# A graph attention kernel: prologue and batch 0 in another order on all engines, fillers in TensorE's waits, and a normalisation with two tensors

## Chip, cores and metric

One core of one Trainium2 chip. The time is device microseconds for the whole program, lower is better.

## The reference

Eight batches of 1024 nodes with 128 features, an adjacency matrix of 1024 x 1024 integers per batch, a weight matrix W (128 x 128) and a vector a of 2 x 128. In short:

```
h  = relu(layernorm(x))                      # over the 128 features
Wh = h @ W.T;  si = Wh @ a1;  sj = Wh @ a2
e  = leaky_relu(si[:, None] + sj[None, :], 0.2)
p  = softmax(where(adj > 0, e, -9e15), axis=-1)
out = x + elu(p @ Wh)
```

## The kernel before

Everything is fp32 but the edge masks. A batch has eight tiles of 128 nodes. The softmax is never formed row by row: exp(leaky_relu(si + sj)) is the larger of two products of exponentials, so that a tile of weights is `min(max(g_row, q), edges)`, one VectorE operation over 128 x 1024, where g_row (PSUM) holds a factor of each target node on all partitions, q is a factor of the source node and edges is 0 or very large. The products of these weights with v (Wh and a column of ones, scaled by exp(sj - m)) give numerator and denominator. A tiny multiple of the sum over all nodes (tiny_row) is added, for rows without edges.

The steps of a batch n, with the names that the prediction uses:

- VectorE: `row_statistics(n)` (mean and variance), GpSimd: `reciprocal_deviation`, VectorE: `normalise(n, half)`, eight operations of 128 x 128 into xn.
- TensorE: `fill_hT(n, half)` transposes xn, four tiles a half; ScalarE: `drain_hT` takes it with relu into hT and sums it, `widen_hsum` spreads the sum.
- TensorE: `fill_wh(n, 0..2)` multiplies by W.T and the score columns u (16 instructions, 3 + 3 + 2 tiles); before, the last fill also has the product for the sum row. ScalarE: `drain_wh`, then `exp_factors` (g_col, q_col), and `drain_sum` into tiny_row.
- VectorE: `score_maxima` (sjmax). TensorE: `fill_m` transposes it. VectorE: `score_shift` (minus_m). ScalarE: `exp_shifted` (b_col). GpSimd: `scale_rows` (v).
- TensorE: `fill_g` writes g_row, eight transposes, only after all eight edge_weights of the batch before.
- ScalarE: `mark_edges(n, c)` turns two tiles of the adjacency matrix (1 MB) into edges. VectorE: `edge_weights(n, jt)`, eight a batch. TensorE: `sum_source(n, jt)`, 16 instructions for each jt up to 5, `finish_tiles(n)` for jt 6 and 7.
- The outputs of batch n - 1 (copy_bank, division on GpSimd, elu, residual) run beside batch n.

An fp32 product is two instructions, a transpose one. Every engine has its order written out by hand, with counting semaphores; an engine that waits holds all that is behind in its order. All loads are issued by SyncE in one order: x of batch 0 in two halves, the parameters, tile 0 of the adjacency matrix, x(1), tile 1, chunks 1 to 3 of batch 0, chunk 0 of batch 1, x(2), the other chunks of batch 1. At the start TensorE runs fillers (`warm(count)`, products of the identity that nobody reads), and `u` is made of the product a (`a_product`, W with a).

VectorE's order in a batch n is: edge_weights 0, 1, (copy_bank 0), 2, (copy_bank 1, 2, denominators), row_statistics(n+2), edge_weights 3, 4, normalise(n+2, 0), edge_weights 5, score_maxima(n+1), normalise(n+2, 1), score_shift(n+1), edge_weights 6, 7, elu(n-1).

Of the kernel before, what the change touches and what calls it, by code (L numbers as in the profile page):

```python
# [14 lines left out]
def graph_attention_kernel(nc, x, adj, adj_turned, params, out):  # L15
# [20 lines left out]
    DRAINS = 5  # L36
# [8 lines left out]
    with ctx:  # L45
# [55 lines left out]
        m_filled, wh_ready = sem("m_filled"), sem("wh_ready")  # L101
# [71 lines left out]
        @block.sync  # L173
        def _(sp):
            def load_x(n):
                sp.dma_start(tiles(xs[:, n]), x[n]).then_inc(x_loaded[n], 16)

            def load_adj(n, c):
                slot = CHUNKS * (n % 2) + c
                wait(sp, edges_ready, CHUNKS * (n - 2) + c + 1)  # L180
                sp.dma_start(adj_cols[:, slot], adj_turned[n, :, 2 * c:2 * c + 2]).then_inc(adj_loaded[slot], 16)

            def store(n):
                sp.wait_ge(res_ready, n + 1)
                sp.dma_start(out[n], tiles(res[:, :])).then_inc(stored, 16)

            sp.dma_start(tiles(xs[:, 0, 0:HN]), x[0, :, 0:HT]).then_inc(x_head_loaded, 16)
            sp.dma_start(tiles(xs[:, 0, HN:N]), x[0, :, HT:TILES]).then_inc(x_loaded[0], 16)
            sp.dma_start(w_all[:, :], params).then_inc(w_loaded, 16)
            sp.dma_start(adj_cols[:, 0, 0:1], adj_turned[0, :, 0:1]).then_inc(adj_head_loaded, 16)  # L190
            load_x(1)
            sp.dma_start(adj_cols[:, 0, 1:2], adj_turned[0, :, 1:2]).then_inc(adj_loaded[0], 16)
            for c in range(1, CHUNKS):
                load_adj(0, c)
            load_adj(1, 0)
            load_x(2)
            for c in range(1, CHUNKS):
                load_adj(1, c)
            for n in range(BATCHES):
                if n + 3 < BATCHES:  # L200
                    load_x(n + 3)
                if n + 2 < BATCHES:
                    for c in range(CHUNKS):
                        load_adj(n + 2, c)
                if n > 0:
                    store(n - 1)
            for k, i in enumerate(LAST_ORDER):
                cols = slice(i * D, (i + 1) * D)
                sp.wait_ge(last_res, k + 1)
                sp.dma_start(out[LAST, :, i], last[:, cols]).then_inc(last_stored[i], 16)  # L210

            def general_tile(n, r, t):
                sp.dma_start(gen_adj, adj_t[bass.ds(n, 1), :, t:t + 1, :].rearrange("o p t j -> p (o t j)")
                             ).then_inc(gen_adj_loaded, 16)
                sp.wait_ge(gen_res_ready, r + 1)
                sp.dma_start(out[bass.ds(n, 1), :, t:t + 1, :].rearrange("o p t d -> p (o t d)"), gen_res
                             ).then_inc(gen_stored, 16)

            def general_end():
                sp.wait_ge(gen_stored, 16 * BATCHES * TILES)  # L220

            general_path(sp, None, general_tile, general_end)
            sp.wait_ge(stored, 16 * LAST)
            for i in range(TILES):
                sp.wait_ge(last_stored[i], 16)
# [59 lines left out]
        def _(act):  # L285
# [20 lines left out]
            def drain_sum(n):  # L306
                t0, t1 = WH_FILLS[-1]
                o = (t1 - t0) * UW + 2
                wait(act, num_copied, len(BANKS) * (n - 1))
                nc.scalar.activation(tiny_row[:, n % 2, 0:D], prep[(1 + len(WH_FILLS)) % 3][:, o:o + D], ACT.Copy, scale=TINY  # L310
                                     ).then_inc(drained, 1)
# [31 lines left out]
            drain_hT(0, 0)  # L343
            act.wait_ge(adj_head_loaded, 16)
            nc.scalar.activation(edges[:, 0], adj_cols[:, 0, 0], ACT.Relu, scale=LARGE).then_inc(head_marked, 1)
            drain_hT(0, 1)
            drain_wh(0, 0)
            widen_hsum(0)
            drain_wh(0, 1)
            drain_wh(0, 2)  # L350
            exp_factors(0)
            drain_sum(0)
            exp_shifted(0)
            act.wait_ge(adj_loaded[0], 16)
            nc.scalar.activation(edges[:, 1], adj_cols[:, 0, 1], ACT.Relu, scale=LARGE).then_inc(edges_ready, 1)
            prepare(1)
            mark_edges(0, 1)
            mark_edges(0, 2)
            for i in range(len(WH_FILLS)):
                drain_wh(1, i)  # L360
            drain_sum(1)
            mark_edges(0, 3)
            for n in range(BATCHES):
                if n < LAST:
# [4 lines left out]
                    if n > 0:  # L369
                        for i in range(len(WH_FILLS)):  # L370
                            drain_wh(n + 1, i)
                        drain_sum(n + 1)
                    exp_factors(n + 1)
                if n > 0:
                    exp_of_negative_part(n - 1)
                if n < LAST:
                    exp_shifted(n + 1)
                    mark_edges(n + 1, 2)
                    mark_edges(n + 1, 3)
# [38 lines left out]
        def _(dve):  # L418
# [17 lines left out]
            def normalise(n, half):  # L436
                for t in range(half * HT, (half + 1) * HT):
                    done = nc.vector.tensor_scalar(xn[:, t * D:(t + 1) * D], x_of(n, t, t + 1),  # L438
                                                   stats[:, n % 2, t, 1:2], rstd[:, t:t + 1], ALU.subtract, ALU.mult)
# [52 lines left out]
            normalise(0, 0)  # L492
            dve.wait_ge(rstd_ready, 2)
            normalise(0, 1)
            dve.wait_ge(a_product, 1)
            nc.vector.tensor_copy(u[:, 0:2], acc[0][:, 0:2]).then_inc(u_ready, 1)
            row_statistics(1)
            dve.wait_ge(rstd_ready, 3)
            xn_free(1)
            normalise(1, 0)  # L500
            score_maxima(0)
            normalise(1, 1)
            score_shift(0)
            for n in range(BATCHES):
                edge_weights(n, 0)
                edge_weights(n, 1)
                if n > 0:
                    copy_bank(n - 1, 0)
                edge_weights(n, 2)
                if n > 0:  # L510
# [45 lines left out]
            dve.wait_ge(y_ready, LAST)  # L556
            for k, i in enumerate(LAST_ORDER):
# [49 lines left out]
        def _(pe):  # L607
            def fill_hT(n, half):
                pe.wait_ge(xn_ready, 2 * n + half + 1)
                wait(pe, drained, DRAINS * (n - 1) + 4 + half)  # L610
# [5 lines left out]
            def fill_wh(n, i):  # L616
                t0, t1 = WH_FILLS[i]
                bank = prep[(2 + i) % 3]
                if i == 0:
                    wait(pe, m_ready, n)  # L620
# [4 lines left out]
                if t1 == TILES:  # L625
                    pe.wait_ge(hsum_ready, n + 1)
                    last = nc.tensor.matmul(bank[:, (t1 - t0) * UW:(t1 - t0 + 1) * UW], hsum_wide[:, :], u[:, :],  # L627
                                            start=True, stop=True)
                last.then_inc(prep_filled, 1)

            def fill_m(n):
                pe.wait_ge(sjmax_ready, n + 1)
                pe.wait_ge(drained, DRAINS * n + 3)
# [51 lines left out]
            warm(5)  # L685
            pe.wait_ge(w_loaded, 16)
            nc.tensor.matmul(acc[0][:, 0:2], w_rows[:, :], a_cols[:, :], start=True, stop=True).then_inc(a_product, 1)
            warm(6)
            fill_hT(0, 0)
            fill_hT(0, 1)  # L690
# [4 lines left out]
            fill_g(0)  # L695
            for n in range(LAST):
                fill_hT(n + 1, 0)
                fill_hT(n + 1, 1)
                sum_source(n, 0)
                sum_source(n, 1)  # L700
                for i in range(len(WH_FILLS)):
                    fill_wh(n + 1, i)
                sum_source(n, 2)
                sum_source(n, 3)
                fill_m(n + 1)
                sum_source(n, 4)
                sum_source(n, 5)
# [67 lines left out]
```

## Time and profile before

| | |
|---|---|
| median of 3 runs | 170.37 us (170.01 to 170.47) |
| profiled execution, its own time | 170.28 us |
| its span, first to last instruction | 168.5 us |
| busy: TensorE, VectorE, ScalarE, GpSimd | 92%, 84%, 64%, 37% of the span |
| mean granted clock of TensorE | 0.988 |

The rows of the profile come from that one execution; its time is 1.8 us above its span. PE is TensorE's matmul, PEld its weight load, DVE VectorE, ACT ScalarE, POOL GpSimd, SPq SyncE's queue. An entry in brackets is the idle time ahead of an instruction, with what ended it.

### The profile page before, as it was taken

The page shows a single profiled execution, that of the slowest core. Times are in us where ns is not written, and L with a number is a line of the kernel's source. Part 1 is how long each engine was busy: PE and PEld are TensorE (multiplying, and loading weights), DVE is VectorE, ACT ScalarE, POOL GpSimd, SP SyncE. Part 2 cuts the span into 40 slices and gives each one's busy share as a digit, 9 for nine tenths or more (in the row PEclk, how much of TensorE's full clock was granted, in tenths as well). Part 3 has the DMA queues.
Part 4 walks back from the last instruction along what each step waited for, and adds up shares of the span by engine and source line. Part 5 has one row for each costly group of instructions (what it writes and reads, how often), then busy time and mean ns, then how long its engine had stood idle before and what let it go on. Part 6 is the DMA issues. An engine that isn't in the chain of part 4 may idle for free.

```text
span 168.5 us, 3361 instructions
## 1 busy us (share of the span) xinstructions
PE 154.3 (92%) x1329; PEld 152.0 (90%) x1329; DVE 142.3 (84%) x264; ACT 108.1 (64%) x161; POOL 63.1 (37%) x50
## 2 busy tenths in 40 slices
PE   5688996999999999999999999999999999999920
PEld 5677996999999999999999999999999999899920
DVE  1756499799998999899989999899989538999980
ACT  3066999955965698486875597459748877050560
POOL 2431330405345164608062524525453116143441
PEclk9999999999999999999999999999999999999995
DMA  5999999999972999099925996299503000300321
GB/s 156 372 427 424 426 416 417 417 418 421 417 319 99 356 428 375 12 309 422 428 89 187 383 424 259 109 350 420 247 0 124 4 0 2 124 4 0 140 82 41
DMA packets 8371, 42.33 MB, mean 251 GB/s; under 512 B 928, under 2 KB 2080, under 8 KB 4384
## 3 DMA queue, kind: packets, MB, share of 16 engines
q1 hardware_dynamic: 8352, 42.08, 62.5%
q8 instruction: 12, 0.20, 0.5%
q14 instruction: 7, 0.06, 0.1%
HBM read 37.88 MB, written 4.19 MB: 250 GB/s over the span
## 4 chain that ended last, share of the span: by engine, by line
PE 71%; DVE 16%; ACT 4%; DMA 2%; issue 2%; SPq 0%; POOLq 0%; POOL 0%
PE acc L646 53%; DVE weights L464 7%; PE prep L623 7%; PE g_row L641 4%; PE prep L612 4%; DMA w_all<-in_params 2%; DVE y L543 2%; PE acc L681 2%; ACT hT L288 1%; DVE xn L438 1%; DVE num L539 1%; ACT edges L327 1%; PE prep L627 1%; DVE hT L549 1%; DVE stats L422 1%
## 5 line engine op out<-in xcount | busy, mean ns | idle before, releaser
L646 PE MATMUL acc<-v,weights 128*128 128x129 f32 x1024 | 119.7, 275 | 0.9 <-DVE weights L464 0.5
L646 PEld LDWEIGHTS acc<-v,weights 128*128 128x128 f32 x1024 | 117.0, 192 | 1.7 <-DVE weights L464 0.7
L464 DVE SCALAR_TENSOR_TENSOR weights<-g_row,q_col,edges 128x1024 f32<-128x1024 f32 x64 | 79.4, 1275 | 7.3 <-PE g_row L641 5.0
L327 ACT ACTIVATE edges<-adj_cols 128x2048 bf16<-128x2048 int32 x31 | 58.8, 1906 | 25.5 <-DVE weights L464 25.5
L236 POOL TENSOR_TENSOR v<-wh,b_col 128x1032 f32<-128x1032 f32 (+2 forms) x9 | 15.4, 1720 | 36.9 <-ACT b_col L321 36.9
L231 POOL TENSOR_TENSOR rstd<-var,neg_half 128x8 f32<-128x8 f32 (+1 forms) x9 | 13.5, 1503 | 40.0 <-DVE var L427 40.0
L438 DVE TENSOR_SCALAR xn<-xs,stats,rstd 128x128 f32<-128x128 f32 x64 | 22.8, 418 | 2.1 <-POOL rstd L231 2.1
L248 POOL TENSOR_TENSOR res<-ey,xs 128x1024 f32<-128x1024 f32 x7 | 16.5, 2356 | 12.8 <-DVE ey L483 12.8
L623 PE MATMUL prep<-w_all,hT 128*128 128x130 f32 x128 | 15.9, 276 | 0.5 <-ACT hT L288 0.5
L623 PEld LDWEIGHTS prep<-w_all,hT 128*128 128x128 f32 x128 | 15.0, 191 | 1.1 <-ACT hT L288 0.7
L242 POOL TENSOR_TENSOR y<-num,rden 128x1024 f32<-128x1024 f32 x7 | 13.3, 1897 | 7.0 <-DVE rden L479 7.0
L422 DVE BATCH_NORM_STATS2 stats<-xs 128x6 f32<-128x256 f32 x32 | 11.3, 414 | 4.0 <-DMA xs<-in_x 4.0
L288 ACT ACTIVATE hT<-prep 128x512 f32<-128x512 f32 x16 | 9.3, 584 | 7.8 <-PE prep L612 7.8
L332 ACT ACTIVATE ey<-y 128x1024 f32<-128x1024 f32 x7 | 7.4, 1058 | 7.0 <-POOL y L242 7.0
L303 ACT ACTIVATE wh<-prep 128x390 f32<-128x390 f32 (+1 forms) x24 | 9.6, 453 | 1.1 <-PE prep L623 0.7
L473 DVE TENSOR_TENSOR num<-acc,tiny_row 128x387 f32<-128x387 f32 (+1 forms) x21 | 10.1, 509 | 0.0
L612 PE MATMUL prep<-ident,xn 128*128 128x128 f32 x64 | 9.2, 291 | 0.0
L483 DVE SCALAR_TENSOR_TENSOR ey<-ey,y 128x1024 f32<-128x1024 f32 x7 | 8.5, 1214 | 0.0
L641 PE MATMUL g_row<-ident,g_col 128*128 128x128 f32 x64 | 8.4, 274 | 0.0
L612 PEld LDWEIGHTS prep<-ident,xn 128*128 128x128 f32 x64 | 8.1, 153 | 0.0
L334 ACT ACTIVATE ey<-ey 128x1024 f32<-128x1024 f32 x7 | 7.4, 1058 | 0.2
L641 PEld LDWEIGHTS g_row<-ident,g_col 128*128 128x128 f32 x64 | 7.1, 137 | 0.1
(46 smaller groups left out, 67.8 us busy)
## 6 DMA issues: line engine op xcount, KB each, us to landing
adj_cols<-in_adj_turned SPq DMA_DIRECT2D x31, 1024.0 KB, 12.6
xs<-in_x SPq DMA_DIRECT2D x7, 512.0 KB, 5.7
out<-res SPq DMA_DIRECT2D x7, 512.0 KB, 3.0
adj_cols<-in_adj_turned SPq DMA_DIRECT2D x2, 512.0 KB, 6.0
xs<-in_x SPq DMA_DIRECT2D x2, 256.0 KB, 2.9
out<-xn SPq DMA_DIRECT2D x8, 64.0 KB, 1.6
w_all<-in_params SPq DMA_DIRECT2D x1, 129.0 KB, 4.1
```

What stands on the lines that cost most here:

```text
L231: nc.gpsimd.tensor_tensor(rstd[:, t0:t1], var[:, t0:t1], neg_half[:, t0:t1], ALU.pow).then_inc(rstd_ready, 1)
L236: nc.gpsimd.tensor_tensor(v[:, n % 2, t0:t1], wh[:, n % 2, t0:t1, 2:2 + NW], b_col[:, t0:t1].unsqueeze(2).to_broadcast([P, t1 - t0, NW]), ...
L242: nc.gpsimd.tensor_tensor(tiles(y[:, :]), num[:, :, 0:D], spread(rden[:, :], TILES), ALU.mult).then_inc(y_ready, 1)
L248: nc.gpsimd.tensor_tensor(res[:, :], ey[:, :], xs[:, n], ALU.add).then_inc(res_ready, 1)
L327: nc.scalar.activation(edges[:, 2 * c:2 * c + 2], adj_cols[:, slot], ACT.Relu, scale=LARGE).then_inc(edges_ready, 1)
L422: last = nc.vector.bn_stats(stats[:, par, 2 * q:2 * q + 2].rearrange("p r s -> p (r s)"), pair)
L438: done = nc.vector.tensor_scalar(xn[:, t * D:(t + 1) * D], x_of(n, t, t + 1), stats[:, n % 2, t, 1:2], rstd[:, t:t + 1], ALU.subtract, ALU ...
L464: nc.vector.scalar_tensor_tensor(weights[:, jt], g_row[:, :], q_col[:, n % 2, jt:jt + 1], edges[:, jt], ALU.max, ALU.min).then_inc(weighte ...
L612: last = nc.tensor.transpose(prep[half][:, t * P:(t + 1) * P], xn[:, (half * HT + t) * D:(half * HT + t + 1) * D], ident[:, :])
L623: last = nc.tensor.matmul(bank[:, (t - t0) * UW:(t - t0 + 1) * UW], hT[:, t * P:(t + 1) * P], u[:, :], start=True, stop=True)
L641: last = nc.tensor.transpose(g_row[:, t * P:(t + 1) * P], g_col[:, t:t + 1].to_broadcast([P, P]), ident[:, :])
L646: return nc.tensor.matmul(bank_of(i), weights[:, jt, i * P:(i + 1) * P], v[:, n % 2, jt], start=jt == 0 and i % 3 == 0, stop=jt == TILES - ...
```

## The change

SyncE issues x(1) ahead of tile 0 of the adjacency matrix. On ScalarE the first marks of edges come behind exp_factors(0), all of batch 0's marks ahead of prepare(1), exp_factors right behind drain_wh, and drain_sum behind exp_shifted, with a semaphore of its own. The product for the sum row moves from fill_wh into fill_m, ahead of the wait for sjmax. On VectorE, batch 0 alone, u is copied between the halves of normalise(0), and the halves of normalise(1) lie ahead of and behind edge_weights(0, 2), each after the wait that it had. On TensorE the fillers are 10, 3, 2 and 4 (before 5 and 6), and batch 0 has an order of its own. The normalisation is scalar_tensor_tensor with the reciprocal deviation as a broadcast second tensor, where it was tensor_scalar with two per-partition scalars.

```diff
-    DRAINS = 5
+    DRAINS = 4
...
             sp.dma_start(w_all[:, :], params).then_inc(w_loaded, 16)
+            load_x(1)
             sp.dma_start(adj_cols[:, 0, 0:1], adj_turned[0, :, 0:1]).then_inc(adj_head_loaded, 16)
-            load_x(1)
...
             def drain_sum(n):
-                t0, t1 = WH_FILLS[-1]
-                o = (t1 - t0) * UW + 2
+                act.wait_ge(m_ready, n + 1)
                 wait(act, num_copied, len(BANKS) * (n - 1))
-                nc.scalar.activation(tiny_row[:, n % 2, 0:D], prep[(1 + len(WH_FILLS)) % 3][:, o:o + D], ACT.Copy, scale=TINY
-                                     ).then_inc(drained, 1)
+                nc.scalar.activation(tiny_row[:, n % 2, 0:D], prep[2][:, P + 2:P + UW], ACT.Copy, scale=TINY
+                                     ).then_inc(sum_drained, 1)
...
             drain_hT(0, 0)
+            drain_hT(0, 1)
+            widen_hsum(0)
+            for i in range(len(WH_FILLS)):
+                drain_wh(0, i)
+            exp_factors(0)
             act.wait_ge(adj_head_loaded, 16)
             nc.scalar.activation(edges[:, 0], adj_cols[:, 0, 0], ACT.Relu, scale=LARGE).then_inc(head_marked, 1)
-            drain_hT(0, 1)
-            drain_wh(0, 0)
-            widen_hsum(0)
-            drain_wh(0, 1)
-            drain_wh(0, 2)
-            exp_factors(0)
-            drain_sum(0)
             exp_shifted(0)
             act.wait_ge(adj_loaded[0], 16)
             nc.scalar.activation(edges[:, 1], adj_cols[:, 0, 1], ACT.Relu, scale=LARGE).then_inc(edges_ready, 1)
+            mark_edges(0, 1)
+            drain_sum(0)
+            mark_edges(0, 2)
+            mark_edges(0, 3)
             prepare(1)
-            mark_edges(0, 1)
-            mark_edges(0, 2)
             for i in range(len(WH_FILLS)):
                 drain_wh(1, i)
-            drain_sum(1)
-            mark_edges(0, 3)
+            exp_factors(1)
...
                     if n > 0:
                         for i in range(len(WH_FILLS)):
                             drain_wh(n + 1, i)
-                        drain_sum(n + 1)
-                    exp_factors(n + 1)
+                        exp_factors(n + 1)
                 if n > 0:
                     exp_of_negative_part(n - 1)
                 if n < LAST:
                     exp_shifted(n + 1)
+                    drain_sum(n + 1)
...
-                    done = nc.vector.tensor_scalar(xn[:, t * D:(t + 1) * D], x_of(n, t, t + 1),
-                                                   stats[:, n % 2, t, 1:2], rstd[:, t:t + 1], ALU.subtract, ALU.mult)
+                    done = nc.vector.scalar_tensor_tensor(xn[:, t * D:(t + 1) * D], x_of(n, t, t + 1),
+                                                          stats[:, n % 2, t, 1:2], rstd[:, t:t + 1].to_broadcast([P, D]),
+                                                          ALU.subtract, ALU.mult)
...
             normalise(0, 0)
+            dve.wait_ge(a_product, 1)
+            nc.vector.tensor_copy(u[:, 0:2], acc[0][:, 0:2]).then_inc(u_ready, 1)
             dve.wait_ge(rstd_ready, 2)
             normalise(0, 1)
-            dve.wait_ge(a_product, 1)
-            nc.vector.tensor_copy(u[:, 0:2], acc[0][:, 0:2]).then_inc(u_ready, 1)
             row_statistics(1)
-            dve.wait_ge(rstd_ready, 3)
-            xn_free(1)
-            normalise(1, 0)
             score_maxima(0)
-            normalise(1, 1)
             score_shift(0)
             for n in range(BATCHES):
                 edge_weights(n, 0)
                 edge_weights(n, 1)
+                if n == 0:
+                    dve.wait_ge(rstd_ready, 3)
+                    xn_free(1)
+                    normalise(1, 0)
                 if n > 0:
                     copy_bank(n - 1, 0)
                 edge_weights(n, 2)
+                if n == 0:
+                    normalise(1, 1)
...
             dve.wait_ge(y_ready, LAST)
+            dve.wait_ge(sum_drained, BATCHES)
...
             def fill_hT(n, half):
                 pe.wait_ge(xn_ready, 2 * n + half + 1)
-                wait(pe, drained, DRAINS * (n - 1) + 4 + half)
+                wait(pe, wh_ready if half else drained, n if half else DRAINS * n)
...
                 if i == 0:
-                    wait(pe, m_ready, n)
+                    wait(pe, sum_drained, n)
...
-                if t1 == TILES:
-                    pe.wait_ge(hsum_ready, n + 1)
-                    last = nc.tensor.matmul(bank[:, (t1 - t0) * UW:(t1 - t0 + 1) * UW], hsum_wide[:, :], u[:, :],
-                                            start=True, stop=True)
...
             def fill_m(n):
+                pe.wait_ge(drained, DRAINS * n + 3)
+                pe.wait_ge(hsum_ready, n + 1)
+                nc.tensor.matmul(prep[2][:, P:P + UW], hsum_wide[:, :], u[:, :], start=True, stop=True)
                 pe.wait_ge(sjmax_ready, n + 1)
-                pe.wait_ge(drained, DRAINS * n + 3)
...
-            warm(5)
+            warm(10)
             pe.wait_ge(w_loaded, 16)
             nc.tensor.matmul(acc[0][:, 0:2], w_rows[:, :], a_cols[:, :], start=True, stop=True).then_inc(a_product, 1)
-            warm(6)
+            warm(3)
             fill_hT(0, 0)
+            warm(2)
             fill_hT(0, 1)
...
             fill_m(0)
             fill_g(0)
+            warm(4)
             for n in range(LAST):
-                fill_hT(n + 1, 0)
-                fill_hT(n + 1, 1)
+                if n > 0:
+                    fill_hT(n + 1, 0)
+                    fill_hT(n + 1, 1)
                 sum_source(n, 0)
                 sum_source(n, 1)
+                if n == 0:
+                    sum_source(n, 2)
+                    fill_hT(n + 1, 0)
+                    fill_hT(n + 1, 1)
+                    sum_source(n, 3)
                 for i in range(len(WH_FILLS)):
                     fill_wh(n + 1, i)
-                sum_source(n, 2)
-                sum_source(n, 3)
-                fill_m(n + 1)
+                if n > 0:
+                    sum_source(n, 2)
+                    sum_source(n, 3)
+                    fill_m(n + 1)
                 sum_source(n, 4)
+                if n == 0:
+                    fill_m(n + 1)
                 sum_source(n, 5)
                 fill_g(n + 1)
                 finish_tiles(n)
```

## Rows read from the trace of the kernel before

**Rows 1.** The page, parts 1 and 2: busy us (share), and GB/s in 40 slices.

```profile
PE 154.3 (92%) x1329; PEld 152.0 (90%) x1329; DVE 142.3 (84%) x264; ACT 108.1 (64%) x161; POOL 63.1 (37%) x50
...
GB/s 156 372 427 424 426 416 417 417 418 421 417 319 99 356 428 375 12 309 422 428 89 187 383 424 259 109 350 420 247 0 124 4 0 2 124 4 0 140 82 41
```

**Rows 2.** The chain of waits: start us, us, what.

```profile
28.57 3.57 PE acc L646 x32
...
142.10 0.04 DVE weights L464
```

**Rows 3.** Timeline of VectorE, a middle batch: start us, us, engine, line.

```profile
101.33 0.29 DVE L453 TENSOR_REDUCE minus_m<-prep 128x1 f32<-128x128 f32 x1 [0.15 <-PE prep L634]
...
105.77 2.48 DVE L464 SCALAR_TENSOR_TENSOR weights<-g_row,q_col,edges 128x1024 f32<-128x1024 f32 x2 [0.64 <-PE g_row L641]
```

**Rows 4.** Timeline of all engines, 0 to 21 us.

```profile
1.59 2.50 PE L681 MATMUL acc<-ident 128*128 128x128 f32 x10 [1.59 <-POOL ident L256]
...
5.67 2.14 DVE L438 TENSOR_SCALAR xn<-xs,stats,rstd 128x128 f32<-128x128 f32 x8 [0.34 <-POOL rstd L231]
...
5.85 0.59 PE L687 MATMUL acc<-w_all 128*128 128x2 f32 x2 [1.75 <-DMA w_all<-in_params]
...
6.30 2.91 PE L681 MATMUL acc<-ident 128*128 128x128 f32 x12
...
9.00 1.91 PE L612 MATMUL prep<-ident,xn 128*128 128x128 f32 x8
...
10.68 1.05 ACT L345 ACTIVATE edges<-adj_cols 128x1024 bf16<-128x1024 int32 x1
...
11.63 0.59 ACT L288 ACTIVATE hT<-prep 128x512 f32<-128x512 f32 x1
...
15.92 2.58 DVE L464 SCALAR_TENSOR_TENSOR weights<-g_row,q_col,edges 128x1024 f32<-128x1024 f32 x2
...
17.26 3.84 PE L646 MATMUL acc<-v,weights 128*128 128x129 f32 x32 [0.51 <-DVE weights L464]
```

**Rows 5.** Timeline of VectorE and TensorE, the end of batch 0.

```profile
21.89 1.43 DVE L422 BATCH_NORM_STATS2 stats<-xs 128x6 f32<-128x256 f32 x4
...
23.43 2.47 DVE L464 SCALAR_TENSOR_TENSOR weights<-g_row,q_col,edges 128x1024 f32<-128x1024 f32 x2
...
29.22 0.28 DVE L453 TENSOR_REDUCE minus_m<-prep 128x1 f32<-128x128 f32 x1
...
29.42 2.46 DVE L464 SCALAR_TENSOR_TENSOR weights<-g_row,q_col,edges 128x1024 f32<-128x1024 f32 x2
...
32.03 1.06 PE L641 MATMUL g_row<-ident,g_col 128*128 128x128 f32 x8
```

**Rows 6.** The load of x(2), the one of L176 issued after 6.0 us.

```profile
L176 SPq DMA_DIRECT2D xs<-in_x x1: 450/450/450, 6.1 to 6.1; - x1
...
DMA to landing us min/median/max: 15.3/15.3/15.3
```

**Rows 7.** Windows: stretch, us, busy us (instructions) of each engine, clock, DMA share.

```profile
26.83:28.25 1.42, 0.00 (x0) 0.00 (x1) 1.42 (x5) 1.42 (x2) 0.00 (x0) 1.00 1.02 415
...
160.00:162.00 2.00, 1.19 (x11) 1.00 (x9) 1.85 (x9) 1.39 (x5) 1.05 (x3) 1.00 0.26 74
...
164.00:165.00 1.00, 0.00 (x0) 0.00 (x0) 0.28 (x1) 0.00 (x0) 0.45 (x1) 0.69 0.30 89
```

**Rows 8.** Groups of instructions by line: count, busy us, mean ns, idle before.

```profile
L464 DVE SCALAR_TENSOR_TENSOR weights<-g_row,q_col,edges 128x1024 f32<-128x1024 f32 x64 | 79.4, 1275 | 7.3 <-PE g_row L641 5.0 <-ACT edges L327 2.2
L438 DVE TENSOR_SCALAR xn<-xs,stats,rstd 128x128 f32<-128x128 f32 x64 | 22.8, 418 | 2.1 <-POOL rstd L231 2.1
...
L483 DVE SCALAR_TENSOR_TENSOR ey<-ey,y 128x1024 f32<-128x1024 f32 x7 | 8.5, 1214 | 0.0
...
L549 DVE SCALAR_TENSOR_TENSOR hT<-hT,y 128x128 f32<-128x128 f32 x8 | 2.3, 287 | 0.5 <-ACT hT L385 0.5
```

More of the change, by code:

```diff
@@ L100, in graph_attention_kernel @@
         prep_filled, drained, hsum_ready = sem("prep_filled"), sem("drained"), sem("hsum_ready")
-        m_filled, wh_ready = sem("m_filled"), sem("wh_ready")
+        m_filled, wh_ready, sum_drained = sem("m_filled"), sem("wh_ready"), sem("sum_drained")
         sjmax_ready, m_ready = sem("sjmax_ready"), sem("m_ready")
```

## The prediction

> **What bounds the kernel now.** I read the busy shares first [rows 1]: TensorE is busy for 154.3 of 168.5 us and VectorE for 142.3. Such shares are averages over stages, so the next view is the chain of waits [rows 2]. From 28.57 us, right behind the transpose of the maxima, it stays on TensorE without a gap until g_row of the last batch is written, and from 142.10 it runs along VectorE to the end. So every microsecond that fill_g(1), at 32.0, moves, moves the end, as long as two things hold: TensorE's work in later batches is the same, and VectorE keeps its small reserve. The reserve is in [rows 3]: in a middle batch VectorE waits 0.15 us before minus_m and 0.64 us for g_row, 0.8 us a batch together. The timeline of the start [rows 4] shows where TensorE isn't full: fillers and fill_hT(0) run at the slow spacing until 10.9 us (9.00 + 1.91), and its first product starts at 17.26. The timeline of batch 0's end [rows 5] shows what comes last there: row_statistics(2) at 21.89, edge_weights(0,3) and (0,4), normalise and (0,5), then minus_m and edge_weights(0,6) and (0,7). The last question is when x of batch 2 is there, which nobody waits for now: issued at 6.1 us, landed 15.3 us later, at 21.4 [rows 6].
>
> **The prologue (gain, and how much).** A filler is two instructions; 12 instructions lie between 6.30 and 9.00, (9.00 - 6.30)/12 = 0.22 us each, and eight transposes up to 10.91 keep (1.91 - 0.4)/7 = 0.21; high level 3.57/32 = 0.11 us, from the products of the chain [rows 2, 4]. After the change ten fillers (20 instructions at 0.21 from 1.59) end at 5.9, beside the landing of w_all (5.8, the start of L687), so they cost nothing. The product a takes 0.45 (5.85 to 6.30), three fillers 1.3 at the slow spacing: fill_hT(0,0) starts at 7.6 and not at 9.00. With four transposes (0.85), four filler instructions (0.85) and four transposes (0.85), plus 0.2 for the last to end, hT's second half can be drained at 10.4 at the low level. If the clock rises during the fillers (before, the spacing stayed slow until 10.9, 5.1 us after TensorE took up work at 5.85; from 1.59 that would be 6.7) it is 8.9. Before it was 11.63, behind mark of tile 0 (1.05 us on ScalarE), which the change puts after exp_factors. From that drain to the first edge_weights it is 15.92 - 11.63 = 4.3 us [rows 4]; the sum product (0.22) leaves it, so 4.05. The moved mark (1.05) now runs beside fill_m(0) and fill_g(0) (nine transposes, 9 x 0.11 + 0.2 = 1.2 us) and is about covered; uncovered it would cost at most 1.05. The four fillers behind fill_g(0), 8 x 0.11 = 0.9, end before edge_weights(0,0) is done (1.27 after g_row). So edge_weights(0,0) starts at s = 13.0 to 14.4 where it was 15.92: a gain of 1.5 to 2.9 us up to here.
>
> **The new order of batch 0.** VectorE now does edge_weights 0 and 1 (2.47), normalise(1,0) (1.1), edge_weights 2 (1.2), normalise(1,1) (1.1), then row_statistics(2): it gets there at s + 5.9 = 18.9 to 20.3. Edges 2 and 3 come from chunk 1. Tile 0's mark ends at about s; behind it come exp_shifted (0.3), tile 1's mark (1.0) and chunk 1's (twice a one-tile mark less its fixed part, 1.9): s + 3.2, before s + 3.6, where they are used. Chunk 1 lands in time: 425 GB/s [rows 1] is 2.5 us for 1 MB and 1.2 for x, three chunks and x follow it up to 21.4, so it is there at 12.7. But x of batch 2 lands at 21.4. The order in which SyncE issues is changed only ahead of it (x(1) before the first adjacency tile); the bytes in front are the same and the rate stays at 416 to 428 GB/s from slice 3 on [rows 1], so the queue is full, and I keep 21.4. **VectorE idles 1.1 to 2.5 us there, and edge_weights 3 stand behind that wait**. From there, by the rows of the same stretch [rows 5]: 21.42, row statistics and variance up to edge_weights(0,3) 23.43 - 21.89 = 1.54, edge_weights(0,3) 1.27, so 24.24; TensorE follows 0.07 later, 24.3. Now TensorE's new order sum_source(0,3), fill_wh(1), sum_source(0,4): 3 x 1.79 (3.57/2), 29.68 (a transpose or product starts 0.11 after the one before and ends some 0.27 after its own start: fill_g's eight take 1.06 = 7 x 0.11 + 0.27). fill_m(1) with the sum product in it, 0.22 + 0.11, end of the result 0.16: 30.17. score_shift was the step that came right after the transpose; now VectorE waits for it: minus_m to edge_weights(0,6) 0.2 (29.22 to 29.42) and 0.04 of signal, 30.41. edge_weights 6 and 7: 2.46, 32.87. fill_g(1) must wait for edge_weights 7 (it overwrites g_row): 32.94. TensorE itself would be free at 30.01 + 1.79 = 31.8. Before, fill_g(1)'s first transpose started at 32.03 [rows 5]. That is 0.9 us later, and two restarts of TensorE after idle cost about 0.1 each against a full pipe (two product groups after a wait took 3.84 [rows 4], in a full pipe 3.57 + 0.16 = 3.73); one of them is on the path for certain. Sum: +0.9 to +1.1, I take **+1.0**. Bounds: x(2) could land 0.3 to either side, and restarts 0 to 0.2: +0.5 to +1.4.
>
> The cost is thus of order: before, TensorE idled 1.43 ahead of fill_m(1) (26.83 to 28.25, [rows 7]) but VectorE's edge_weights 6 and 7 were done at 29.42 + 2.46 = 31.88, just in time. Before, fill_wh(1) came ahead of sum_source(0,2) and fill_m(1) ahead of sum_source(0,4). Now fill_wh(1) comes after sum_source(0,3), and fill_m(1) one group later, so VectorE's last two products come a microsecond late.
>
> **Normalisation.** TENSOR_SCALAR of 128x128 takes 0.34 us and is followed after (2.14 - 0.34)/7 = 0.26 [rows 4, 8]. The nearest row to the new form is L549, SCALAR_TENSOR_TENSOR of the same size, 0.287, its follower 0.2 after its start; a pointer scalar may add 0.06 (L464 against L483, 1275 and 1214 ns). So 0.21 to 0.27: between -0.2 and +0.05 us for four. No normalise lies on the sum above. Over all 64 the mean is 418 ns, 0.08 above that, 0.6 us a batch, so some are held up; with the new form this may go, but it would only lengthen VectorE's waits. To hurt, eight of them must cost 0.8 us more than now, over 0.1 each, which no row suggests.
>
> **Other moves.** drain_sum after m_ready (about 0.3 on ScalarE), exp_factors ahead of exp_of_negative_part, sum product in fill_m: the same operations, TensorE's work per middle batch unchanged, and ScalarE's slack there hides it (busy 64% of the span). In batch 1, mark(1,0) and (1,1) now stand between exp_factors(1) (28.9 by the sum above) and exp_shifted(1), so scale_rows(1) ends at about 34.9; its first reader starts behind finish_tiles(0), at about 37.5, so it is hidden. If this cover were gone it would cost what is over. The added wait for sum_drained at the end finds it long done.
>
> **The gap and TensorE's clock.** TensorE has sum_source 0 to 2 and fill_hT(1) done at s + 1.34 + 5.37 + 0.87 = s + 7.6, 20.6 to 22.0, and then idles until 24.3: 2.3 to 3.7 us. At the kernel's end TensorE stops at about 161.2 (1.19 us busy from 160) and the row from 164 to 165 has clock 0.69: it fell at about 164.4, after 3.2 us of idle [rows 7]. The 1.43 us of idle at 26.83 left it at 1.00. A gap of 3.7 could do the same, one of 2.3 less likely. While it's low each instruction takes 0.1 us longer, so work goes at half its rate. At the start 5.1 us of work passed until it rose, so the price is 0 if it doesn't fall, and up to 2.5 us if it does; I take 1.8. The Trainium skill ("TensorE: Matmul & The Clock Gate", Part 1) says that an idle array falls back to half clock; by that rule the result would be the second case below, by the row for 26.83 the first.
>
> **Rivals.** (A) The sum: x(2) decides, +1.0, 170.28 + 1.0 = 171.3 (span 169.5). (B) The same, and the clock falls in the gap: +2.8, 173.1. For it the gap of up to 3.7, against it that the fall at the end needed nearly as much. (C) No difference: x(2) lands 0.6 to 1.4 earlier, or the restarts and the signal steps are shorter: 169.9 to 170.8. The rows speak for it weakly, as a landing depends on the slowest of 16 DMA engines. (D) Faster: x(2) isn't binding, because it lands below 20.4, and VectorE goes on at 18.9 to 20.3. Then everything from 21.42 moves by -1.1 to -2.5 and the sum is -0.1 to -1.5, 168.8 to 170.2, middle 169.5. It decides from a landing of 19.9 on. Against it is the row itself. (E) VectorE becomes the bound by the new form: from 0.1 us each on, 8 x (cost - 0.1) a batch; at +0.15 each it is 8 x 0.15 - 0.8 = 0.4 a batch, 7 x 0.4 = 2.8 us; I put it with B.
>
> **How the numbers follow.** A 0.47, B with E 0.20, C 0.16, D 0.17. A measurement of this kernel tells 0.3% (0.5 us) from no change. The profiled execution took 170.28 and the median is 170.37, so the sum needs no shift. The time is A's, 171.3, its own range 170.8 to 171.7. The range of 8 in 10 takes in C, the better half of B and the upper half of D: 169.6 to 173.3. Faster 0.17, same 0.18, slower 0.65: signs of D, C, and A with B.
>
> **What would show it.** First product near 14.3 to 15.7 (before 17.26). Row statistics of batch 2 starting at 21.4 after idle, released by the DMA of xs: the step on which all hangs; without that wait the prediction is wrong to the fast side. A TensorE gap up to about 24.3. edge_weights(0,6) released by fill_m at 30.4, fill_g(1) released by edge_weights, at about 33.0, then no gap up to fill_g(7), as before. Product spacing of 0.11 behind the gap (0.21 would be B). Normalise of 128x128 at 0.27 to 0.35 us, none above 0.5.

## The result and the profile after

The changed kernel takes 174.22 us (median of 4 runs, 173.6 to 176.34), the kernel before 170.21 in the same runs: ratio 1.0219, 95% interval 1.0179 to 1.0259. The execution of 176.34 us is over 1.5% above the fastest of its kernel, which counts as a slow state, and is left out of the ratio. By the medians the change makes it slower by 4.0 us, by the ratio by 3.7: about four times what was forecast, and above the range. The profiled execution took 174.39 us with a span of 172.5.

The page first, busy time and granted clock in 40 slices of 4.3 us:

```profile
PE 156.8 (91%) x1345; PEld 155.1 (90%) x1345; DVE 142.9 (83%) x264; ACT 109.0 (63%) x161; POOL 63.1 (37%) x50
...
PEclk9999965999999999999999999999999999999996
```

TensorE has 16 instructions more but 2.5 us more of busy time ([rows 1]): slices 6 and 7, from about 21.6 to 30.2 us, have a clock of 0.6 and 0.5. The chain of waits shows what led there:

```profile
5.80 16.11 DMA xs<-in_x
...
21.94 1.43 DVE stats L420 x4
...
23.47 1.29 DVE weights L463
...
24.81 3.81 PE acc L646 x16
28.62 2.47 PE prep L625 x16
31.08 1.79 PE acc L646 x16
...
36.06 1.06 PE g_row L641 x8
```

Before, it ran along TensorE's own work from 28.57 us on ([rows 2]). Now its first 24.8 us are SyncE's issues, the load of x(2), and what VectorE does behind it. From 36.06 it is TensorE without a gap again. TensorE's timeline, against [rows 4, 5]:

```profile
1.59 4.59 PE L681 MATMUL acc<-ident 128*128 128x128 f32 x20 [1.59 <-POOL ident L256]
...
6.91 0.60 PE L614 MATMUL prep<-ident,xn 128*128 128x128 f32 x4
...
14.04 5.63 PE L646 MATMUL acc<-v,weights 128*128 128x129 f32 x48 [0.49 <-DVE weights L463]
...
19.50 1.04 PE L614 MATMUL prep<-ident,xn 128*128 128x128 f32 x8
...
24.81 3.81 PE L646 MATMUL acc<-v,weights 128*128 128x129 f32 x16 [4.27 <-DVE weights L463]
...
28.41 2.67 PE L625 MATMUL prep<-w_all,hT 128*128 128x130 f32 x16
```

The prologue works: fill_hT(0,0) starts at 6.91 (before 9.00) at the high level, the first product at 14.04 (before 17.26). Then comes a gap of 4.27 us, and sum_source(0,3), 16 instructions, takes 3.81 where it took 1.9. VectorE in the same stretch, against [rows 5]:

```profile
12.70 2.48 DVE L463 SCALAR_TENSOR_TENSOR weights<-g_row,q_col,edges 128x1024 f32<-128x1024 f32 x2 [0.62 <-PE g_row L641]
...
17.33 1.13 DVE L436 SCALAR_TENSOR_TENSOR xn<-xs,stats,rstd 128x128 f32<-128x128 f32 x4
21.94 1.42 DVE L420 BATCH_NORM_STATS2 stats<-xs 128x6 f32<-128x256 f32 x4 [3.48 <-DMA xs<-in_x]
...
31.54 0.17 DVE L446 TENSOR_REDUCE sjmax<-wh 128x1 f32<-128x8 f32 x1 [3.35 <-ACT wh L303]
...
33.24 0.29 DVE L452 TENSOR_REDUCE minus_m<-prep 128x1 f32<-128x128 f32 x1 [0.41 <-PE prep L634]
33.45 2.47 DVE L463 SCALAR_TENSOR_TENSOR weights<-g_row,q_col,edges 128x1024 f32<-128x1024 f32 x2
```

It is done with normalise(1,1) at 18.46 and waits 3.48 us for x(2). The windows (us, busy time of TensorE, its weight loads, VectorE, ScalarE and GpSimd with counts, granted clock, DMA share, GB/s) show what TensorE's clock did in that wait:

```profile
22.00:23.00 1.00, 0.00 (x0) 0.00 (x0) 1.00 (x4) 0.00 (x0) 0.00 (x0) 1.00 1.06 442
23.00:24.00 1.00, 0.00 (x0) 0.00 (x0) 0.97 (x4) 0.00 (x0) 0.36 (x1) 0.53 0.96 401
24.00:25.00 1.00, 0.19 (x1) 0.20 (x2) 1.00 (x2) 0.00 (x0) 1.00 (x1) 0.50 1.01 418
...
28.00:29.00 1.00, 1.00 (x6) 1.00 (x6) 0.18 (x1) 0.00 (x0) 0.00 (x0) 0.50 1.09 442
29.00:30.00 1.00, 1.00 (x7) 1.00 (x6) 0.00 (x0) 0.05 (x1) 0.00 (x0) 0.55 1.01 422
```

A mean of 0.53 in the microsecond from 23.0 means that the clock fell from 1.00 (2.4 GHz) to 0.50 (1.2 GHz) at 23.06, 2.5 us after the last transpose had ended (20.54). It rose at 29.9 (0.55), 5.1 us after TensorE had taken up work at 24.81, as, by the spacing of its instructions, it stayed slow for 5.1 us of work at the start of the kernel before. The mean clock was 0.973 to 0.979 in all four executions of the changed kernel and 0.983 to 0.993 in those of the kernel before that were made beside the experiments, so the fall was hardly an accident of the profiled one. The Trainium skill ("TensorE: Matmul & The Clock Gate", Part 1) says that an idle array falls back to half clock; by that rule the trace agrees.

### The profile page after: what moved, and what is told of

It reads as the page before. It is cut to its first block, busy times and chain, and to the rows that moved or that the text cites. A ratio compares the mean times of both kernels' runs of the same rounds, so it can differ in the third digit from the quotient of the medians.

```text
span 172.5 us, 3399 instructions
## 1 busy us (share of the span) xinstructions
PE 156.8 (91%) x1345; PEld 155.1 (90%) x1345; DVE 142.9 (83%) x264; ACT 109.0 (63%) x161; POOL 63.1 (37%) x50
## 4 chain that ended last, share of the span: by engine, by line
PE 69%; DVE 14%; DMA 9%; SPq 3%; issue 2%; POOLq 0%; POOL 0%
PE acc L646 53%; DMA xs<-in_x 9%; PE prep L625 8%; DVE weights L463 6%; PE g_row L641 4%; PE prep L614 3%; DVE y L544 2%; SPq L181 1%; DVE num L540 1%; PE prep L632 1%; DVE hT L550 1%; DVE stats L420 1%; DVE rden L542 1%; DVE num L472 1%; DVE ey L482 1%
## 5 line engine op out<-in xcount | busy, mean ns | idle before, releaser
L646 PE MATMUL acc<-v,weights 128*128 128x129 f32 x1024 | 121.9, 278 | 5.2 <-DVE weights L463 4.8
L646 PEld LDWEIGHTS acc<-v,weights 128*128 128x128 f32 x1024 | 118.6, 194 | 6.0 <-DVE weights L463 5.2
L236 POOL TENSOR_TENSOR v<-wh,b_col 128x1032 f32<-128x1032 f32 (+2 forms) x9 | 15.4, 1719 | 39.7 <-ACT b_col L320 39.7
L436 DVE SCALAR_TENSOR_TENSOR xn<-xs,stats,rstd 128x128 f32<-128x128 f32 x64 | 23.5, 427 | 0.3 <-POOL rstd L231 0.3
L625 PE MATMUL prep<-w_all,hT 128*128 128x130 f32 x128 | 16.6, 284 | 0.1
L625 PEld LDWEIGHTS prep<-w_all,hT 128*128 128x128 f32 x128 | 15.8, 200 | 0.3 <-ACT hT L288 0.3
L472 DVE TENSOR_TENSOR num<-acc,tiny_row 128x387 f32<-128x387 f32 (+1 forms) x21 | 10.1, 508 | 0.0
L681 PE MATMUL acc<-ident 128*128 128x128 f32 x38 | 7.1, 357 | 1.6 <-POOL ident L256 1.6
L614 PE MATMUL prep<-ident,xn 128*128 128x128 f32 x64 | 8.5, 274 | 0.0
L681 PEld LDWEIGHTS acc<-ident 128*128 128x128 f32 x38 | 6.6, 265 | 1.6 <-POOL ident L256 1.6
```

The source lines that it names most:

```text
L236: nc.gpsimd.tensor_tensor(v[:, n % 2, t0:t1], wh[:, n % 2, t0:t1, 2:2 + NW], b_col[:, t0:t1].unsqueeze(2).to_broadcast([P, t1 - t0, NW]), ...
L436: done = nc.vector.scalar_tensor_tensor(xn[:, t * D:(t + 1) * D], x_of(n, t, t + 1), stats[:, n % 2, t, 1:2], rstd[:, t:t + 1].to_broadcas ...
L614: last = nc.tensor.transpose(prep[half][:, t * P:(t + 1) * P], xn[:, (half * HT + t) * D:(half * HT + t + 1) * D], ident[:, :])
L625: last = nc.tensor.matmul(bank[:, (t - t0) * UW:(t - t0 + 1) * UW], hT[:, t * P:(t + 1) * P], u[:, :], start=True, stop=True)
L646: return nc.tensor.matmul(bank_of(i), weights[:, jt, i * P:(i + 1) * P], v[:, n % 2, jt], start=jt == 0 and i % 3 == 0, stop=jt == TILES - ...
L681: last = nc.tensor.matmul(acc[1][:, 0:P], ident[:, :], ident[:, :], start=True, stop=True)
```

## The experiments

Each ratio is to the kernel before, on the same chip in the same series; its median there was 169.97 to 170.18 us.

**Fillers in the gap.**

```diff
                     fill_hT(n + 1, 1)
+                    pe.wait_ge(sum_drained, 1)
+                    for _ in range(18):
+                        nc.tensor.matmul(prep[2][:, 0:P], ident[:, :], ident[:, :], start=True, stop=True)
                     sum_source(n, 3)
```

> The changed kernel with 18 fillers (36 instructions, some 4.0 us) put into TensorE's gap ahead of sum_source(0,3), on a bank that nobody reads then. Theory 1 (the wait for x(2) costs 1.5 us, the fall of the clock behind it 2.5 us): the clock stays at 1.00 behind the gap, products at 0.11, the wait for x(2) stays as it is, and the time goes from 174.2 to about 171.7. Rival (the clock's fall does not count, the time is lost by the order of TensorE's work alone): 174.2, no change. If the fillers run late past 24.8, up to 0.3 us more in both.

Measured: 172.44 us, ratio 1.0121 (1.0089 to 1.0152). TensorE's timeline:

```profile
20.91 4.18 PE L711 MATMUL prep<-ident 128*128 128x128 f32 x36
24.93 1.95 PE L647 MATMUL acc<-v,weights 128*128 128x129 f32 x16
...
33.65 1.06 PE L642 MATMUL g_row<-ident,g_col 128*128 128x128 f32 x8 [1.07 <-DVE weights L464]
```

The 16 products take 1.95 again, and fill_g(1) starts at 33.65 and not at 36.06. x(2) was there at 21.80 (0.14 earlier) and the fillers ended 0.25 late, so the clock's fall had cost 36.06 - 33.65 - 0.14 + 0.25 = 2.5 us in these two executions; by the ratios it is 1.0% (1.7 us, and their intervals allow 0.8 to 2.5). The time came out 0.7 above what was expected. The rest, 1.2%, is the wait and the order.

**x(2) one chunk earlier.**

```diff
-            load_adj(1, 0)
             load_x(2)
+            load_adj(1, 0)
```

> The changed kernel with x(2) issued one chunk earlier, ahead of chunk 0 of batch 1. Theory 1: x(2) lands at about 19.4 and not at 21.9, the gap on TensorE is 1.8 us and not 4.3, the clock stays up: 2.5 us for the landing and 2.5 us for the clock, 169.2. If the clock falls even so, 171.7. Rival (VectorE is held by something else than x(2), or TensorE's order alone costs the time): 173.5 to 174.2.

Measured: 169.01 us, ratio 0.9938 (0.9915 to 0.9961). One line of SyncE's order takes 2.8% off. The median is what was expected, but its steps aren't shown: in the profiled execution (170.83 us, an upper one of 168.4 to 171.6) x(2) landed at 20.5 and not at 19.4, and row statistics of batch 2 start at 20.61:

```profile
20.61 1.42 DVE L420 BATCH_NORM_STATS2 stats<-xs 128x6 f32<-128x256 f32 x4 [2.21 <-DMA xs<-in_x]
```

and TensorE's gap is 3.00 us (expected 1.8), behind which it works at the high level:

```profile
23.48 2.05 PE L646 MATMUL acc<-v,weights 128*128 128x129 f32 x16 [3.00 <-DVE weights L463]
...
32.30 1.06 PE L641 MATMUL g_row<-ident,g_col 128*128 128x128 f32 x8 [1.07 <-DVE weights L463]
```

**fill_wh(1) ahead of sum_source(0,3).**

```diff
-                    sum_source(n, 3)
                 for i in range(len(WH_FILLS)):
                     fill_wh(n + 1, i)
+                if n == 0:
+                    sum_source(n, 3)
```

> The changed kernel with fill_wh(1) ahead of sum_source(0,3), so that it runs in the gap. Theory 1: the gap is cut in two, 0.9 and 1.6 us, the clock stays up (2.5 us), and fill_wh's 1.79 us leave the path, of which VectorE's normalise(2,1) gives back all but some 0.8 to 1.5; fill_g(1) at about 32.1 as before the change, time 170.3 (169.9 to 170.8). Rival (the wait for x(2) alone sets the end, whatever TensorE does in it): 174.2, or 171.7 if only the clock is saved.

Measured: 170.43 us, ratio 1.0008 (0.9983 to 1.0032), as expected: back to the time before, with x(2) still awaited, 3.25 us at 21.63. TensorE's timeline shows the gap cut in two, and no fall of the clock:

```profile
20.89 2.02 PE L625 MATMUL prep<-w_all,hT 128*128 128x130 f32 x16 [0.43 <-ACT hT L288]
24.52 3.84 PE L646 MATMUL acc<-v,weights 128*128 128x129 f32 x32 [1.60 <-DVE weights L463]
...
31.83 1.06 PE L641 MATMUL g_row<-ident,g_col 128*128 128x128 f32 x8 [1.35 <-DVE weights L463]
```

Against the first experiment this isolates the order, as both wait for x(2) and neither loses the clock: 1.1% by the ratios. Counted in the traces from the start of row_statistics(2) to fill_g(1), the kernel before takes 32.03 - 21.89 = 10.1 us, this one 10.2, the one with fillers 11.6 (11.85 less the 0.25 that they were late), the changed kernel 14.1. So the wait for x(2) by itself eats the prologue's gain and costs nothing against before (21.94 and 21.89); the loss is 1.5 us for the order and 2.5 for the clock.

**The normalisation alone, in the kernel before** (the diff's normalise, nothing else).

> The kernel before with the new form of normalisation alone. Theory 1 (it takes the same time and lies off the path): 170.2 within 0.3, first of four still near 1.4 us in the middle batches where GpSimd's division runs beside it, as the changed kernel's rows show. Rival (it loads VectorE so that its reserve is gone): over 0.5 us slower.

Measured: 170.04 us, ratio 0.9998 (0.9974 to 1.0023). No difference.

**The prologue alone, in the kernel before:** x(1) first, fillers 10, 3 and 2, tile 0's mark behind exp_factors(0), u copied between the halves of normalise(0).

```diff
-            warm(5)
+            warm(10)
...
-            warm(6)
+            warm(3)
             fill_hT(0, 0)
+            warm(2)
             fill_hT(0, 1)
```

> The kernel before with the new prologue alone (x(1) first, fillers 10, 3 and 2, tile 0's mark behind exp_factors(0), u copied between the halves); batch 0 keeps its old order on all engines. Theory 1: edge_weights(0,0) starts at about 12.8 where it was 15.9, but row_statistics(2) waits for x(2) until 21.6 to 21.9, so nothing of the 3 us arrives: 170.0 to 170.6. TensorE then idles some 4 us ahead of sum_source(0,3); if its clock falls there, most of that is hidden by the wait for sjmax, and up to 1 us more, 171. Rival (the prologue's gain arrives and only the order of batch 0 loses it): 167.5 to 168.5.

Measured: 170.64 us, ratio 1.0030 (1.0002 to 1.0057). VectorE's timeline:

```profile
13.60 2.62 DVE L464 SCALAR_TENSOR_TENSOR weights<-g_row,q_col,edges 128x1024 f32<-128x1024 f32 x2
18.41 1.28 DVE L464 SCALAR_TENSOR_TENSOR weights<-g_row,q_col,edges 128x1024 f32<-128x1024 f32 x1 [2.19 <-ACT edges L327]
21.75 1.43 DVE L422 BATCH_NORM_STATS2 stats<-xs 128x6 f32<-128x256 f32 x4 [2.05 <-DMA xs<-in_x]
```

It starts edge_weights(0,0) 2.3 us earlier than [rows 4] and row_statistics(2) only 0.14 earlier than [rows 5]: nothing arrives. TensorE's gap here is 2.04 us where some 4 were expected, and the clock stays up.

**Both repairs:** x(2) one chunk earlier and fill_wh(1) earlier.

> The changed kernel with x(2) issued ahead of chunk 0 of batch 1 and fill_wh(1) ahead of sum_source(0,3). Theory 1: the landing at 20.5 and not 21.6 moves all of the second variant's path by 1.0 us, to fill_g(1) at 30.8 and 169.0; with a landing at 19.4, 168.0. Rival (VectorE's own work behind, not the landing, sets it): 170.2, as with fill_wh moved alone.

Measured: 168.37 us (4 runs), ratio 0.9888 (0.9835 to 0.9942), 0.6 better than the first figure given. The order of issue is that of the second experiment, but x(2) landed 13.2 us after its issue at 5.3, at 18.5, and not 15.2 after it at 20.5. The order of issue alone does not fix the landing to better than 2 us. (The two series ran on different chips, so a part of this may lie between chips.)

**x(2) three chunks earlier, and a batch 0 that can use it.**

```diff
-            for c in range(1, CHUNKS):
-                load_adj(0, c)
-            load_adj(1, 0)
+            load_adj(0, 1)
+            load_adj(0, 2)
             load_x(2)
+            load_adj(0, 3)
+            load_adj(1, 0)
...
-            mark_edges(0, 3)
             prepare(1)
+            mark_edges(0, 3)
...
-                    sum_source(n, 3)
                 for i in range(len(WH_FILLS)):
                     fill_wh(n + 1, i)
+                if n == 0:
+                    sum_source(n, 3)
...
-                if n == 0:
-                    fill_m(n + 1)
```

In batch 0 too fill_m(1) now comes ahead of sum_source(0,4), as in the later batches.

> The changed kernel with x(2) issued ahead of chunk 3 of batch 0, fill_wh(1) ahead of sum_source(0,3), fill_m(1) ahead of sum_source(0,4), and the last marks of batch 0 behind prepare(1). Theory 1: x(2) lands before VectorE gets to row_statistics(2) at 18.4, no engine idles long, fill_g(1) at about 29.2, and the prologue's gain arrives: 167.2, at most 168.0 if chunk 3 lands late. Rival (the gain is lost elsewhere too, in a wait for edges or rstd): 169 to 170.

Measured: 167.27 us (167.05 to 167.87), ratio 0.9822 (0.9780 to 0.9864). This version beats both kernels. TensorE's timeline:

```profile
23.00 1.95 PE L647 MATMUL acc<-v,weights 128*128 128x129 f32 x16
24.79 0.39 PE L633 MATMUL prep<-w_all,hsum_wide 128*128 128x130 f32 x2
25.20 0.32 PE L635 MATMUL prep<-ident,sjmax 128*128 128x128 f32 x1
25.36 3.74 PE L647 MATMUL acc<-v,weights 128*128 128x129 f32 x32
29.00 1.06 PE L642 MATMUL g_row<-ident,g_col 128*128 128x128 f32 x8
```

x(2) landed at 15.4, before VectorE came to it. fill_g(1) starts at 29.00, 3.0 us ahead of [rows 5], without a wait: the whole gain of the prologue (14.21 against 17.26 at the first product) now reaches the end.

**Row statistics of batch 2 behind edge_weights(0,4).**

```diff
-                if n + 2 < BATCHES:
+                if n > 0 and n + 2 < BATCHES:
                     row_statistics(n + 2)
                 edge_weights(n, 3)
                 edge_weights(n, 4)
+                if n == 0:
+                    row_statistics(n + 2)
```

> The changed kernel with row_statistics(2) behind edge_weights(0,4), nothing else moved. Theory 1: edge_weights(0,3) and (0,4) no longer stand behind the wait for x(2), TensorE has no gap there and its clock stays up; the wait now stands ahead of normalise(2,0), which also waits 1.6 us for the reciprocal deviation, from 23.4 to 25.1. fill_g(1) then at about 31.2: 169.3. Rival (the landing sets the end wherever the wait stands): 171.7 to 174.2.

Measured: 170.06 us, ratio 0.9994 (0.9969 to 1.0018): 0.8 slower than expected. VectorE's timeline:

```profile
21.91 1.43 DVE L420 BATCH_NORM_STATS2 stats<-xs 128x6 f32<-128x256 f32 x4 [0.98 <-DMA xs<-in_x]
...
25.30 1.14 DVE L436 SCALAR_TENSOR_TENSOR xn<-xs,stats,rstd 128x128 f32<-128x128 f32 x4 [1.75 <-POOL rstd L231]
```

edge_weights(0,3) and (0,4) no longer stand behind the load, but the wait for the reciprocal deviation takes its place, and fill_g(1) starts at 31.56. I had put it at 31.2; normalise(2,0) starts at 25.30 and not at 25.1.

**Half the fillers** (9 where the first experiment has 18).

> The changed kernel with 9 fillers (18 instructions, 2.0 us) at the head of TensorE's gap, so that 2.3 us of idle remain ahead of sum_source(0,3). Theory (the clock falls only in a gap longer than the 3.0 us that one variant with x(2) earlier had without a fall): the clock stays up, the time is that of the variant with 18 fillers, 172.0 to 172.4. Rival (the idle that remains is enough, as in the changed kernel the clock fell 2.5 us after the last transpose): 174.2, with the fall at some 24.8 instead of 23.1.

Measured: 172.47 us, ratio 1.0156 (1.0078 to 1.0235), in two pairs: 171.55 and 171.39 (mean clock 0.994 and 0.993), 173.39 and 173.41 (0.983 for both). The profiled one is of the first pair; its gap is 1.54 us (2.3 had been meant) and the products behind it take the high level's time. A fall of the clock in the second pair would fit the 1.9 us and the clock, but there is no trace of one. So neither side is shown.

**x(2) one chunk later.**

```diff
             load_adj(1, 0)
+            load_adj(1, 1)
             load_x(2)
-            for c in range(1, CHUNKS):
+            for c in range(2, CHUNKS):
                 load_adj(1, c)
```

> The changed kernel with x(2) issued one chunk later, behind chunk 1 of batch 1, which doubles the suspected wait. Theory (the landing of x(2) sets all that follows): it lands 2.4 us or more later, at 24.3 to 25.0, and the time goes up by as much, 176.6 to 177.3; the clock's price stays the same, as it has fallen already. Rival (the clock and the order alone cost the time, the landing little): 174.2 to 175.

Measured: 176.70 us, ratio 1.0366 (1.0302 to 1.0430), 1.4% above the changed kernel (2.5 us), as expected. In the profiled execution, 1.6 us above the median and the longest of the four, x(2) is there at 25.2, just past the 24.3 to 25.0 expected, and TensorE's gap is 7.49 us. The windows:

```profile
23.00:24.00 1.00, 0.00 (x0) 0.00 (x0) 0.00 (x0) 0.00 (x0) 0.00 (x0) 0.79 1.06 442
24.00:25.00 1.00, 0.00 (x0) 0.00 (x0) 0.00 (x0) 0.00 (x0) 0.00 (x0) 0.50 1.01 418
...
33.00:34.00 1.00, 1.00 (x7) 1.00 (x7) 0.00 (x0) 0.50 (x1) 0.00 (x0) 0.59 1.03 426
```

The fall is at 23.6, 3.0 us after the last transpose (20.60), the rise at 33.8, 5.7 us after work began at 28.09: the gap is 3.2 us longer, but the slow work behind it only 0.6.

**The landing alone:** the fastest variant, with the changed kernel's order on TensorE.

> The fastest variant so far (x(2) ahead of chunk 3 of batch 0, marks 3 behind prepare(1), fill_wh(1) and fill_m(1) earlier), but with the changed kernel's own order on TensorE: fill_wh(1) behind sum_source(0,3), fill_m(1) behind sum_source(0,4). Theory (this order alone costs about 1 us, as the prediction worked out, where no landing is waited for): fill_g(1) at 30.1 and not 29.0, time ratio about 0.989. Rival (the order costs nothing, all was the landing and the clock): 0.982 as in the fastest.

Measured: 168.65 us, ratio 0.9907 (0.9872 to 0.9942), against 0.9822: the order costs 0.85%, 1.4 us. TensorE's timeline has its two waits, and fill_g(1) 1.6 later than in the fastest, of which 0.4 is a later start of the products (14.60 against 14.21):

```profile
21.82 2.05 PE L647 MATMUL acc<-v,weights 128*128 128x129 f32 x16 [0.72 <-DVE weights L464]
...
30.63 1.06 PE L642 MATMUL g_row<-ident,g_col 128*128 128x128 f32 x8 [1.07 <-DVE weights L464]
```

**The old fillers in the fastest variant** (5 and 6, none elsewhere).

> The fastest variant so far with the fillers of the kernel before (5 and 6, none between the halves of fill_hT(0), none behind fill_g(0)). Theory (the fillers bring the clock up early and start fill_hT(0) earlier): fill_hT(0) starts at 9.0 and runs at the slow spacing, edge_weights(0,0) starts 2.2 us later, at 15.0, and the time ratio is 0.995. Rival (the fillers do nothing, the gain of the prologue is all in the order on ScalarE and VectorE): 0.982 to 0.985.

Measured: 169.67 us, ratio 0.9974 (0.9941 to 1.0007), so the fillers are worth 1.5%. TensorE's timeline:

```profile
9.13 1.92 PE L615 MATMUL prep<-ident,xn 128*128 128x128 f32 x8
...
16.50 5.63 PE L647 MATMUL acc<-v,weights 128*128 128x129 f32 x48 [1.38 <-DVE weights L464]
...
31.29 1.06 PE L642 MATMUL g_row<-ident,g_col 128*128 128x128 f32 x8
```

All that follows is 2.3 us later than in the fastest variant, as fill_hT(0) runs at the slow spacing.

## Why the prediction was wrong

The forecast case, A, has the wait and the order right, and puts the fall of TensorE's clock at nothing. What happened is rival B, which had 0.20 and a price too low. Point by point:

1. **The prologue.** s = 13.0 to 14.4 was worked out, 12.70 measured. The rise was taken from the work that it had needed before (6.7), and it came at about 5.8, as the fillers before w_all ended (instructions from 6.0 on end after 0.28 and not 0.42). Right but for this 0.3 us. The work from there to the last transpose took 7.84 us and not 7.6, so TensorE came to its gap at 20.54, where 20.6 was the early end of the forecast.

2. **The wait for x(2).** Right, and all hung on it: the second experiment, which moves only this load, takes away 2.8% of the time. **Mis-sized: the landing, 21.42, measured 21.94.** With the changed kernel's order of loads row_statistics(2) started behind it at 21.6 to 21.9 in five other executions, and with that of the second experiment it landed at 20.5 or 18.5, so +-0.3 was too narrow a bound.

3. **The order behind it.** The sum was 24.3, 29.68, 30.17, 30.41, 32.94. With the clock kept up by fillers it was 24.93, 30.29 (the sum product's start), 30.8, 31.03, 33.65. Steps and releasers are right, and +1.0 for the order is near the 1.4 us of the landing-alone experiment.

4. **TensorE's clock: the step that failed.** The forecast time has no term for it. The gap was put at 2.3 to 3.7 us; it was 4.27, and of the 0.6 above the upper end 0.5 is the late landing. The price was up to 2.5, and for B 1.8 was taken; it is 2.5 in these two traces. Worst was the chance. The only row that told of a fall [rows 7] gave 3.2 us after the last matmul, a gap of 3.7 was already beyond it, and yet B got 0.20 with E in it. In this trace it took 2.5, and at the ends of the kernels it took anything from 2.1 to 5.3 (last section), so one row could not tell a gap that is safe from one that isn't. By the prediction's own terms the sum is 1.0 for its order and restart, 0.5 for the landing, 2.5 for the clock: 4.0, which is what was measured at fill_g(1) (36.06 - 32.03) and at the end.

5. **Normalisation.** No effect was right, 0.9998 alone. My sign "none above 0.5" was wrong. VectorE's operation and GpSimd's division in a middle batch:

```profile
100.70 2.23 DVE L436 SCALAR_TENSOR_TENSOR xn<-xs,stats,rstd 128x128 f32<-128x128 f32 x4
```

```profile
100.10 1.90 POOL L242 TENSOR_TENSOR y<-num,rden 128x1024 f32<-128x1024 f32 x1
```

Four take 2.23 us beside the division and 1.13 elsewhere, with a longest one of 1.44. In the kernel before it was 2.15, 1.10 and 1.38, so the new form is held up just as the old one. The Trainium skill ("SBUF — State Buffer", Who interferes with whom) says that a VectorE instruction with two inputs in SBUF contends with a GpSimd instruction that reads there; by that rule the trace agrees for the new form. No run here turns the division off, so what holds either form up is read from the overlap alone.

6. **The later batches** are as forecast: from 36.06 to fill_g of the last batch at 145.22 TensorE has no gap, and the tail is unchanged.

The rival D, that the landing isn't binding, is what the fastest variant makes true; its 169.5 was too modest, since it kept the order's cost.

## What to carry to other kernels

Before a prologue is shortened, write down when each load lands that the next stage will read, those too that nobody waits for now: with a full DMA queue the order of issue is the schedule, and here one line of it decided between 2.2% slower and 0.6% faster. A gap that opens on TensorE can cost more than its length: when it may exceed the shortest idle after which any trace shows the clock falling (2.1 us here), give the slow restart a chance of its own at its full price, and move independent work of the next batch into the gap before filling it with dummy products. In such a gap half a microsecond more may bring the whole price.

## What the runs showed of the hardware

- In the gap of batch 0, TensorE's clock fell 2.5 us (changed kernel) and 3.0 us (x(2) one chunk later) after the last instruction, but stayed up in a gap of 3.00 us (x(2) one chunk earlier). Every one of the fourteen traces has such a fall at its end too, behind the last product, and the idle before it is 2.1 to 5.3 us: 3.2 in the kernel before, 4.6 in the changed one, 5.3 with fill_wh(1) moved alone, and 2.1 with the normalisation alone, where the last product ends at 161.07 and the clock falls at 163.2:

```profile
149.83 11.24 PE L647 MATMUL acc<-v,weights 128*128 128x129 f32 x95
```

```profile
163.00:164.00 1.00, 0.00 (x0) 0.00 (x0) 0.48 (x3) 0.62 (x2) 0.45 (x1) 0.59 0.34 93
```

- It rose 5.1 and 5.7 us after work had begun at the low level in batch 0. At the start, where only the spacing of the instructions tells it, it was 5.1 in the kernel before, some 4.2 in the changed kernel, and 3.5 to 5.9 in the other traces with ten fillers.
- A load of 0.5 MB issued at the same place in the same order landed at 18.5 in one execution and at 20.5 in another, on another chip, with the queue full in both. In the order of the fastest variant it landed at 15.4, 16.4 and 16.9.
